# Attention on row tiles of TensorE: rows replicated by matmuls instead of through DRAM, two-bank instructions, new opening order

## The chip, the cores and the metric

The kernel runs on all 8 cores of one Trainium2 chip. Each core computes one batch element with the same program and its own input; nothing passes between cores. The metric is the device time in microseconds of the slowest core. The profile shows one execution, on the slowest core of that execution.

## What is computed

x has shape (8, 512, 128), so each core has 512 tokens of 128 features, in float32. Three layers follow one another, each on a layer norm of x:

```python
x = x + 0.5 * ffn(layernorm(x))
x = x + attention(layernorm(x))
x = x + 0.5 * ffn(layernorm(x))
```

`ffn` is a shared gated unit (128 wide) plus a mixture of 16 experts (64 wide), of which each token takes the best two by the softmax of router logits: silu(gate) * up, weighted, then down. `attention` has 16 heads of 8 features, with rotary positions and a position-dependent scale on queries and keys, a causal mask, softmax over keys with the row's maximum subtracted, and an output projection.

## The kernel before

The 512 tokens are two halves of 256 (h = 0, 1), each two tiles of 128. All engines run programs written out by hand, one call after another; semaphores order them, and the lists at the end of each engine's block set what comes when. PSUM has 8 banks of 512 float32 columns; `claim` waits until a bank's former use has been read.

The feed-forward layers run as n = 0, 1 (first layer) and n = 2, 3 (last layer), one per half. Nine chunks of up and gate weights in five units (`gate_up`, `other_up`, helper line 342) are multiplied in float32r as high and low parts, three matmuls for each product. w_up comes by DMA; ScalarE rounds it (`up_high`, L925), VectorE or POOL makes the low part (`up_low`). The router goes from `logits` (L315) over VectorE (L1188 to L281) to `weights_t` (L323) and `spread_weights` (L333). `ffn_down` (L367) is float32; a float32 matmul is shown as two instructions.

Attention takes the 16 heads in four groups of four. Queries and keys are projected (L376), rotated on VectorE (`rotate`, L1258 and L1259, then L1265) and split into three bfloat16 parts (`split`). The 72 rows of products of a head (3 x 3 parts of 8 features), plus two rows for the negated maximum, are stacked by DMA: the parts are written to DRAM (`part_out`, L748) and read back, replicated, into `qk_st` (`stack_rows`, L751 and L949). Rows 64 to 127 of these tiles are zeroed first (L851, L1318), and all 128 rows are used. `max_scores` gives scores by query row (L407; in the first half the mask by a further matmul, L410). VectorE takes the maxima (L1297; in the second half L1300, with the mask added there). POOL splits a maximum into two parts, `max_t` (L418) turns them, ScalarE copies them, and for most groups a DMA puts them into the rows of the queries; for two groups a further matmul (L436) adds them. `scores` (L433) computes the transposed scores less the maximum; ScalarE takes exp of one bank at a time (L986), POOL zeroes what the mask excludes (`keep`, L820), and `values` (L454) multiplies with the values in four column tiles of 32, in float32. `turn` (L464), `normalise`, `heads_t` (L471), `project` (L478) and `attended` finish a half. `keep_warm` (L485) is filler: matmuls whose results nobody reads. TensorE's list has 8 + 3 of them in the opening and 17 + 3 between the first layer and attention.

In the first layer's list the first half's projections stand among the last units. DMA issues are nearly all on SyncE's queue, in the order x half 0, `first`, w_up unit 0, x half 1, `selectors`, w_up units 1 to 4, `downs`, `late`.

Of the kernel before, what the change touches and what calls it, by code (L numbers as in the profile page):

```python
# [14 lines left out]
ALU = mybir.AluOpType  # L15
# [30 lines left out]
MAXIMA_BY_PE = [(0, 0), (1, 3)]  # L46
# [4 lines left out]
NPART = 3  # L51
SROWS = NPART * NPART * DH
MPARTS = 2
KROWS = SROWS + MPARTS
PAD_ROWS = slice(P // 2, P)
DRAM_PARTS = NPART + NPART + NPART - 1


STACKS_SP = [[(0, 0), (0, 2), (1, 1)], [(eight, cc) for eight in range(2) for cc in range(NPART)]]
STACKS_ACT = [(0, 1), (1, 0), (1, 2)]  # L60


NGRP, GH = 4, 4

E_UNITS = [[[(0, 0, 0), (1, 0, 256)], [(2, 0, 0), (3, 0, 256)], [(hh, 1, hh * P) for hh in range(GH)]],
           [[(hh, 0, 0), (hh, 1, 256)] for hh in range(GH)] +
           [[(0, 2, 0), (1, 2, 256)], [(2, 2, 0), (3, 2, 256)], [(hh, 3, hh * P) for hh in range(GH)]]]
E_AT = [{(hh, j): (u, c) for u, parts in enumerate(us) for hh, j, c in parts} for us in E_UNITS]
NEU = [len(us) for us in E_UNITS]
DIAG = [[u for u, parts in enumerate(us) if parts[0][1] >= 2 * h] for h, us in enumerate(E_UNITS)]  # L70
NDIAG = [len(d) for d in DIAG]

M_UNITS = [[[(hh, 0, hh * P) for hh in range(GH)], [(0, 1, 0), (1, 1, 256)], [(2, 1, 0), (3, 1, 256)]],
           [[(hh, i, 0)] for hh in range(GH) for i in (1, 0)]]
NMU = [len(us) for us in M_UNITS]

PACKS = {"first": (F32, [("ident", P), ("wg", NE), ("rank", HT * NE)]),
         "selectors": (BF16, [("ident_bf", P), ("sel", NPAIR * P), ("pick", GH * P), ("mask_bf", P)]),
         "downs": (F32, [("w_down", NCH * D)]),
         "late": (F32, [(n, D) for n in ("wq", "wqs", "wk", "wks", "wv", "wo", "b_v", "b_o")] +  # L80
                       [(n, 1) for n in ("b_q", "b_qs", "b_k", "b_ks")] +
                       [(n, SEQ) for n in ("cos_q", "sin_q", "cos_k", "sin_k", "mask_add")])}


def build(nc, t, out):
    with ExitStack() as ctx:
# [11 lines left out]
        for pack, (dt, parts) in PACKS.items():  # L98
# [6 lines left out]
        c["pick"] = c["pick"].rearrange("p (h f) -> p h f", f=P)  # L105
# [42 lines left out]
        parts = [sb(f"parts{h}", [P, 2, NPART, HALF], BF16) for h in range(NHALF)]  # L148
        qk_st = [sb(f"qk_st{h}", [P, 2, NH, HALF], BF16) for h in range(NHALF)]
        q_st, k_st = [s[:, 0] for s in qk_st], [s[:, 1] for s in qk_st]  # L150
        v_aug = [sb(f"v_aug{h}", [P, HT, NH, 32]) for h in range(NHALF)]
        dump = sb("dump", [P, 2, SEQ], BF16)
        row_max = [sb(f"row_max{h}", [P, HT, NH]) for h in range(NHALF)]
        neg_max = [sb(f"neg_max{h}", [P, HT, NH]) for h in range(NHALF)]
        m_parts = [sb(f"m_parts{h}", [P, NGRP, HT, MPARTS, GH], BF16) for h in range(NHALF)]
        m_t = [sb(f"m_t{h}", [P, NGRP, HALF], BF16) for h in range(NHALF)]
        probs_a = sb("probs_a", [P, NGRP * NEU[0], SEQ])
        probs_b = sb("probs_b", [P, 2 * NEU[1], SEQ])

        up_whole = probs_b[:].rearrange("p u s -> p (u s)")[:, 0:NCH * 2 * P].rearrange("p (c h f) -> p c h f", c=NCH, h=2)  # L160
        o_sb = sb("o_sb", [P, 2, HALF])
        inv = sb("inv", [P, NHALF, NGRP, HT, GH])
        attn = [sb(f"attn{h}", [P, HT, D]) for h in range(NHALF)]
        attn_t = [sb(f"attn_t{h}", [P, HALF]) for h in range(NHALF)]

        ps = ctx.enter_context(nc.psum_tensor("ps", [P, 8, 512], F32))

        parts_dram = [nc.dram_tensor(f"parts_scratch{h}", [DRAM_PARTS, P, HALF], BF16).ap() for h in range(NHALF)]


        s_x = sems("s_x", NHALF)
        s_first, s_sel, s_downs, s_late, s_one_rows, s_out = (
            sem(n) for n in ("s_first", "s_sel", "s_downs", "s_late", "s_one_rows", "s_out"))
        s_up = sems("s_up", NU)
        s_written = sems("s_written", NHALF)
        s_stack = [sems(f"s_stack{h}_", 2) for h in range(NHALF)]
        s_max_rows = [sems(f"s_max_rows{h}_", NGRP) for h in range(NHALF)]

# [1340 lines left out]
```

## Time and profile before

| what | value |
|---|---|
| time, 3 runs | 131.42, 131.18, 130.29 us; median 131.18 us |
| the profiled execution's own time | 128.65 us |
| its span, first to last instruction, slowest core | 126.9 us (cores 122.6 to 126.9 us) |
| instructions | 2817, of which 998 TensorE matmul instructions |
| moved by DMA | 8.32 MB |

The time is longer than the span: it holds what lies around the instructions too. Busy time of TensorE (PE) includes modelled ends of pipelined matmuls, so from the start of one to the start of the next is what one costs. PEld is weight loads, which overlap.

### The profile page before, as it was taken

The numbers are of one execution on the slowest core, as the hardware profiler recorded it, in microseconds if no ns is written. First come the engines' busy times: TensorE is split into PE (matmuls) and PEld (weight loads), VectorE is DVE, ScalarE is ACT, GpSimd is POOL, SyncE is SP. The second block draws the span as 40 slices with busy tenths as digits, with TensorE's granted clock in tenths as the row PEclk, the third lists the DMA queues.
The fourth block names the chain that finished last, engine by engine and source line by source line (L and its number), as shares of the span: only waits on it lengthen the run. The fifth ranks groups of instructions, "written<-read, shape, count | busy, mean of one in ns | idle before, by whom it ended". The sixth has DMA issues, their size and how long they took to land.

```text
span 126.9 us, 2817 instructions; the slowest of 8 cores (122.6 to 126.9 us)
## 1 busy us (share of the span) xinstructions
PE 112.0 (88%) x998; PEld 92.7 (73%) x998; DVE 85.6 (67%) x261; ACT 60.9 (48%) x132; POOL 51.6 (41%) x98
## 2 busy tenths in 40 slices
PE   0977999999999994876099999999999999999991
PEld 0966997999779993753066568577658979898890
DVE  5355898845479728999079789976105868894741
ACT  4106944745650010017204959697984936891100
POOL 7926980726395120034502860625521518800000
PEclk9999999999999999999958999999999999999999
DMA  3699970000000547636720000000000000000011
GB/s 79 166 265 310 333 250 8 0 0 0 0 5 0 165 121 178 186 120 129 134 53 1 3 6 1 5 1 0 5 0 0 0 5 0 3 0 0 5 41 41
DMA packets 5397, 8.32 MB, mean 66 GB/s; under 512 B 532, under 2 KB 3908, under 8 KB 5252
## 3 DMA queue, kind: packets, MB, share of 16 engines
q1 hardware_dynamic: 4660, 7.29, 21.0%
q10 hardware_dynamic: 724, 0.85, 2.5%
q8 instruction: 8, 0.13, 0.5%
q14 instruction: 5, 0.04, 0.1%
HBM read 6.81 MB, written 1.31 MB: 64 GB/s over the span
## 4 chain that ended last, share of the span: by engine, by line
PE 78%; DMA 12%; DVE 3%; SPq 3%; ACT 1%; issue 1%
PE ps L342 23%; PE ps L367 14%; PE ps L454 8%; PE ps L433 7%; PE ps L407 6%; DMA qk_st<-parts_scratch 6%; DMA probs_b<-in_w_up 5%; PE ps L333 4%; PE ps L485 4%; PE ps L376 3%; PE ps L315 2%; DMA parts_scratch<-parts 2%; PE ps L464 2%; PE ps L436 1%; PE ps L307 1%; SPq L751 1%
## 5 line engine op out<-in xcount | busy, mean ns | idle before, releaser
L342 PE MATMUL ps<-xf_parts,up_parts 128*128 128x256 f32 x216 | 32.3, 303 | 0.0
L342 PEld LDWEIGHTS ps<-xf_parts,up_parts 128*128 128x128 f32 x216 | 29.0, 203 | 1.3 <-issue 1.1
L1300 DVE CUSTOM_DVE_ANT_0 dump<-ps,c_late 128x512 bf16<-128x512 f32 (+1 forms) x32 | 18.3, 620 | 5.0 <-PE ps L407 4.8
L407 PE MATMUL ps<-qk_st 128*128 128x256 bf16 (+1 forms) x96 | 14.3, 276 | 6.0 <-DMA qk_st<-parts_scratch 6.0
L367 PE MATMUL ps<-c_downs,hid 128*128 128x128 f32 x144 | 18.3, 279 | 0.0
L367 PEld LDWEIGHTS ps<-c_downs,hid 128*128 128x128 f32 x144 | 16.9, 192 | 0.9 <-issue 0.6
L811 POOL TENSOR_TENSOR hid<-product,spread 128x512 f32<-128x512 f32 x10 | 13.0, 1313 | 7.0 <-ACT spread L967 5.9
L407 PEld LDWEIGHTS ps<-qk_st 128*128 128x128 bf16 x96 | 9.0, 104 | 9.0 <-issue 6.9
L986 ACT ACTIVATE probs_b<-ps 128x512 f32<-128x512 f32 x28 | 14.4, 590 | 2.2 <-PE ps L433 1.6
L433 PE MATMUL ps<-qk_st 128*128 128x256 bf16 (+1 forms) x96 | 14.0, 256 | 0.6 <-ACT m_t L980 0.6
L1231 DVE TENSOR_TENSOR product<-ps,act 128x512 f32<-128x512 f32 x16 | 10.8, 687 | 3.3 <-PE ps L342 3.1
L485 PE MATMUL ps<-c_first 128*128 128x128 f32 x62 | 10.1, 329 | 3.4 <-DMA c_first<-in_first 3.4
L975 ACT ACTIVATE act<-ps 128x512 f32<-128x512 f32 (+1 forms) x20 | 10.0, 558 | 4.6 <-PE ps L342 2.8
L485 PEld LDWEIGHTS ps<-c_first 128*128 128x128 f32 x62 | 9.5, 241 | 3.4 <-DMA c_first<-in_first 3.4
L980 ACT COPY m_t<-ps 8x256 bf16<-8x256 bf16 x8 | 2.9, 357 | 16.7 <-PE ps L418 16.7
L433 PEld LDWEIGHTS ps<-qk_st 128*128 128x128 bf16 x96 | 8.0, 98 | 3.6 <-ACT probs_b L986 1.0
L820 POOL TENSOR_SCALAR_AFFINE_SELECT probs_b<-probs_b 128x256 f32<-128x256 f32 (+1 forms) x12 | 5.8, 485 | 11.2 <-ACT probs_b L986 10.7
L1163 DVE TENSOR_SCALAR xn<-x_all,mv,rstd 128x128 f32<-128x128 f32 x12 | 5.5, 499 | 6.4 <-POOL rstd L836 6.4
L828 POOL TENSOR_SCALAR neg_max<-row_max 128x8 f32<-128x8 f32 x8 | 1.9, 237 | 18.9 <-DVE row_max L1297 11.4
L454 PE MATMUL ps<-probs_b,v_aug 128*32 128x256 f32 (+1 forms) x128 | 7.7, 358 | 0.1
L967 ACT COPY spread<-ps 128x512 f32<-128x512 f32 x10 | 5.8, 592 | 4.0 <-PE ps L333 4.0
L931 ACT COPY xf<-ps 128x256 f32<-128x256 f32 x6 | 2.2, 371 | 11.1 <-PE ps L307 11.1
(95 smaller groups left out, 182.2 us busy)
## 6 DMA issues: line engine op xcount, KB each, us to landing
c_late<-in_late SPq DMA_DIRECT2D x1, 1794.0 KB, 13.6
qk_st<-parts_scratch SPq DMA_DIRECT2D x9, 192.0 KB
probs_b<-in_w_up SPq DMA_DIRECT2D x4, 256.0 KB, 7.6
parts_scratch<-parts SPq DMA_DIRECT2D x6, 128.0 KB, 2.0
c_downs<-in_downs SPq DMA_DIRECT2D x1, 576.0 KB, 9.1
qk_st<-parts_scratch ACTq DMA_DIRECT2D x3, 192.0 KB
c_selectors<-in_selectors SPq DMA_DIRECT2D x1, 448.0 KB, 5.6
x_all<-in_x SPq DMA_DIRECT2D x2, 128.0 KB, 3.4
```

Source lines behind the costliest of these rows:

```text
L342: last = mm(bank[:, i * HALF:(i + 1) * HALF], up_parts[a][:, ch, side, :], xf_parts[n][:, b, :], start=(e == 0), stop=(e == len(UP_TERMS) ...
L367: last = mm(bank_of["ffn_out", n][:, i * P:(i + 1) * P], hid[:, k % HID_SLOTS, j * HALF + i * P:j * HALF + (i + 1) * P], c["w_down"][:, ch ...
L407: last = mm(bank[:, col + kh * HALF:col + kh * HALF + n], q_st[h][:, head, i * P:(i + 1) * P], k_st[kh][:, head, 0:n], start=True, stop=True)
L433: last = mm(at, k_st[j // 2][:, g * GH + hh, j % 2 * P:(j % 2 + 1) * P], q_st[h][:, g * GH + hh, q0:HALF], start=True, stop=not by_pe)
L454: last = mm(bank[32 * hh:32 * hh + 32, q0:HALF], v_aug[kh][:, j % 2, g * GH + hh, :], prob(h, g, u)[:, col:col + HALF - q0], start=(j == 0 ...
L485: mm(bank[:, 0:P], ident[:], ident[:], start=True, stop=True)
L811: nc.gpsimd.tensor_tensor(hid[:, k % HID_SLOTS, :], product[:, k % PRODUCT_SLOTS, :], spread[:, place % SPREAD_SLOTS, :], ALU.mult).then_i ...
L820: nc.gpsimd.affine_select(out=blocks, in_=blocks, compare_op=ALU.is_ge, fill=0.0, base=0, pattern=[[0, n], [1, P]], channel_multiplier=-1) ...
L975: nc.scalar.activation(act[:, k % ACT_SLOTS, 0:w], bank_of["gate", n, u][:, 0:w], ACT.Silu).then_inc(s_act, 1)
L986: nc.scalar.activation(prob(h, g, u), bank_of["scores", h, g, u], ACT.Exp).then_inc(s_p, 1)
L1231: v.tensor_tensor(out, bank_of["up", n, u][:, 0:w], act[:, k % ACT_SLOTS, 0:w], ALU.mult).then_inc(s_prod, 1)
L1300: v.tensor_tensor_reduce(out=dump[:, place % 2, 0:w], in0=bank[:, 0:w], in1=c["mask_add"][:, SEQ - w:SEQ], scale=1.0, scalar=LOWEST, op0=A ...
```

## The change

Queries and keys stay in a layout in which each group of four heads has its 32 partitions (`strip`), 8 rows to a head. After rotation they are rounded to float32r (`high`, ScalarE) and the rest is kept (`low`, VectorE): two parts instead of three. `select` replicates rows on TensorE by matmuls with 0/1 matrices into the order of the products (three terms of 8 rows a head and two rows of ones, 26 of 32 rows), one bank a group, and ScalarE (six times) or VectorE (twice) copies that to `stacked`. A head then has 32 partitions, and four heads lie in four row tiles. `max_scores` and `scores` run two heads (s = 0, 1) in two row tiles into two neighbouring banks; masks are added on TensorE in both halves by matmuls of 32 columns. The maxima enter by `less_maximum`, which adds them to the queries' rows on TensorE, ScalarE copying the result to `q_less`; no DMA is in it. VectorE's maxima (negated) and ScalarE's exponentials read two banks in one instruction of up to 1024 elements, and `keep` takes 4 x 128 elements at a time.

DRAM scratch, `stack_rows`, the zeroing of padding, `max_t` and the filler between first layer and attention go. The constants are split into `late` and `rows` (biases, cosines and sines, permuted), and `mask_add` and `pick` go. In the opening w_up unit 1 is issued before x half 1, and `selectors` after all w_up; matmuls on zeros (`warm_rows`: 6 and 3 rounds of four matmuls with 32 rows, and 8 rounds of two with 64 rows) come ahead of the wait for the first constants. The lists of all engines are reordered, in the last layer slightly.

```diff
-NPART = 3
-SROWS = NPART * NPART * DH
...
+ROWS = P // 4
+TERMS = {"q": ((0, (0, 1)), (1, (2,))), "k": ((0, (0, 2)), (1, (1,)))}
+MROWS, MPARTS = 3 * DH, 2
...
+            def turned_mask(bank):
+                bank = claim(bank, "mask")
+                pe.wait_ge(s_sel, 16)
+                for b in range(GH):
+                    for g in range(NGRP):
+                        last = mm(bank[strip(g), b * P:(b + 1) * P], c["mask_bf"][:, b * ROWS:(b + 1) * ROWS], c["ident_bf"],
+                                  start=(b == 0), stop=(b == GH - 1), skip_group_check=True)
+                last.then_inc(s_mask, 1)
...
+            def select(h, p, banks):
+                for s in range(2):
+                    claim(banks[s], "rows", h, 2 * p + s)
+                if h == 0 and p == 0:
+                    pe.wait_ge(s_rounded, 6)
+                    pe.wait_ge(s_ones_bf, 1)
+                if p == 0:
+                    pe.wait_ge(s_lo, h + 1)
+                for w in range(2):
+                    for part in range(2):
+                        for s in range(2):
+                            g = 2 * p + s
+                            mm(ps[:, banks[s], w * HALF:(w + 1) * HALF], rounded[strip(g), 1 + 2 * w + part, :],
+                               halves[h][strip(g), part, w, :], start=(w == 0 and part == 0), stop=(w == 0 and part == 1),
+                               skip_group_check=True)
+                for s in range(2):
+                    g = 2 * p + s
+                    last = mm(ps[:, banks[s], HALF:2 * HALF], one_rows[strip(g)].rearrange("p h r -> p (h r)"), ones_bf[strip(g), :],
+                              start=False, stop=True, skip_group_check=True)
+                last.then_inc(s_sel_rows, 1)
...
+            def max_scores(h, g, p, i, bank):
+                two = claim_two(bank, "max_scores", h, g, p, i)
+                if p == 0 and i == 0:
+                    if h == 0 and g == 0:
+                        pe.wait_ge(s_mask_t, 1)
+                        pe.wait_ge(s_eye, 2)
+                    pe.wait_ge(s_stack[h][g], 1)
+                for at in ((0, 1) if h == 0 else (i,)):
+                    col = P * at if h == 0 else 0
+                    w = (2 * h + at + 1) * P
                     for kh in range(h + 1):
                         n = min(w - kh * HALF, HALF)
...
+                        for s in range(2):
+                            rows = strip(2 * p + s)
+                            mm(two[:, s, col + kh * HALF:col + kh * HALF + n], stacked[h][rows, g, at * P:(at + 1) * P],
+                               stacked[kh][rows, g, HALF:HALF + n], start=(col == 0 and kh == 0), stop=False,
+                               skip_group_check=True)
+                for at in ((0, 1) if h == 0 else (i,)):
+                    diag = 2 * P * at if h == 0 else (2 + at) * P
+                    for b in range(GH):
+                        for s in range(2):
+                            rows = strip(2 * p + s)
+                            last = mm(two[:, s, diag + b * ROWS:diag + (b + 1) * ROWS], mask_t[rows, b, :],
+                                      eye_bf[rows, :], start=False, stop=True, skip_group_check=True)
...
+            def less_maximum(h, g, bank):
+                bank = claim(bank, "less", h, g)
+                mm(bank[:, 0:HALF], rounded[:, 0, :], stacked[h][:, g, 0:HALF], start=True, stop=False, skip_group_check=True)
                 pe.wait_ge(s_mp, group(h, g) + 1)
                 for i in range(HT):
...
+                    last = mm(bank[:, i * P:(i + 1) * P], m_parts[h][:, g, i, :], c["ident_bf"], start=False, stop=True,
+                              skip_group_check=True)
+                last.then_inc(s_less_ps, 1)
+            def scores(h, g, side, p, bank):
+                two = claim_two(bank, "scores", h, g, side, p)
+                if side == 0 and p == 0:
+                    pe.wait_ge(s_less, group(h, g) + 1)
+                for j in (2 * side, 2 * side + 1):
                     q0 = max(j - 2 * h, 0) * P
...
+                    col = E_COLS[h][j]
+                    for s in range(2):
+                        rows = strip(2 * p + s)
+                        last = mm(two[:, s, col:col + HALF - q0],
+                                  stacked[side][rows, g, HALF + j % 2 * P:HALF + (j % 2 + 1) * P],
+                                  q_less[rows, g, q0:HALF], start=True, stop=True)
...
+            pe.wait_ge(s_warm, 2)
+            warm_rows(6, P // 4)
+            warm_rows(8, P // 2)
+            warm_rows(3, P // 4)
...
+            select(0, 0, banks=(2, 6))
+            select(0, 1, banks=(7, 3))
+            max_scores(0, 0, 0, 0, bank=4)
+            max_scores(0, 0, 1, 0, bank=0)
+            features(3, bank=2)
+            max_scores(0, 1, 0, 0, bank=6)
+            max_scores(0, 1, 1, 0, bank=4)
+            max_scores(0, 2, 0, 0, bank=2)
+            queries(1, bank=0)
+            max_scores(0, 2, 1, 0, bank=6)
...
+            sp.dma_start(packs["rows"][:], t["rows"].rearrange("(d h) w -> h d w", h=NH)).then_inc(s_rows, 16)
...
+            def high(h):
+                sc.wait_ge(s_rot, 5 * h + 5)
+                nc.scalar.copy(halves[h][:, 0], rotated[:]).then_inc(s_hi, 1)
+            def stack(h, g):
+                sc.wait_ge(s_sel_rows, 2 * h + g // 2 + 1)
+                nc.scalar.copy(stacked[h][:, g, :], bank_of["rows", h, g]).then_inc(s_stack[h][g], 1)
...
+            def exps(h, g, side, p):
+                sc.wait_ge(s_sc, e_place(h, g, side, p) + 1)
+                if h and g >= 2 and side == 0 and p == 0:
                     sc.wait_ge(s_pv, group(h, g - 2) + 1)
...
+                w = E_WIDTH[h][side]
+                nc.scalar.activation(probs(h, g, side)[:, 2 * p:2 * p + 2, 0:w], bank_of["scores", h, g, side, p][:, :, 0:w],
+                                     ACT.Exp).then_inc(s_p, 1)
...
+            def add_rotated(h):
+                dve.wait_ge(s_rot, 5 * h + 4)
+                if h:
+                    dve.wait_ge(s_hi, h)
+                    dve.wait_ge(s_lo, h)
+                v.tensor_tensor(rotated[:], rot_a[:], rot_b[:], ALU.add).then_inc(s_rot, 1)
+            def low(h):
+                dve.wait_ge(s_hi, h + 1)
+                v.tensor_tensor(halves[h][:, 1], rotated[:], halves[h][:, 0].bitcast(F32), ALU.subtract).then_inc(s_lo, 1)
+            def stack(h, g):
+                dve.wait_ge(s_sel_rows, 2 * h + g // 2 + 1)
+                v.tensor_copy(stacked[h][:, g, :], bank_of["rows", h, g]).then_inc(s_stack[h][g], 1)
...
+                    v.tensor_reduce(out[:, 0], two[:, :, 0:P], AX.X, ALU.max, negate=True)
+                    v.tensor_reduce(out[:, 1], two[:, :, P:P + HALF], AX.X, ALU.max, negate=True).then_inc(s_max, 1)
+                    v.tensor_reduce(out[:, i], two[:, :, 0:(3 + i) * P], AX.X, ALU.max, negate=True).then_inc(s_max, 1)
```

## Rows read from the trace of the kernel before

**Rows 1.** The page: its first line, and busy time of each engine.
```profile
span 126.9 us, 2817 instructions; the slowest of 8 cores (122.6 to 126.9 us)
...
PE 112.0 (88%) x998; PEld 92.7 (73%) x998; DVE 85.6 (67%) x261; ACT 60.9 (48%) x132; POOL 51.6 (41%) x98
```

**Rows 2.** Busy time of each engine by stage; the header names the columns.
```profile
core 4: us, PE busy (x) PEld busy (x) DVE busy (x) ACT busy (x) POOL busy (x), PEclk, DMA share, GB/s
3.30:11.30 8.00, 6.53 (x28) 5.94 (x28) 3.29 (x14) 1.98 (x5) 4.74 (x4) 1.00 0.84 228
18.00:42.00 24.00, 24.00 (x185) 20.96 (x185) 17.31 (x48) 11.63 (x24) 11.80 (x17) 1.00 0.04 12
42.00:63.70 21.70, 14.39 (x143) 12.20 (x142) 14.73 (x37) 4.18 (x8) 5.37 (x17) 1.00 0.60 146
63.70:98.10 34.40, 34.27 (x403) 23.40 (x403) 23.36 (x89) 23.72 (x53) 13.16 (x34) 0.95 0.03 6
98.10:126.90 28.80, 26.08 (x210) 23.59 (x208) 18.92 (x55) 13.47 (x30) 7.92 (x12) 1.00 0.04 11
...
63.70:72.00 8.30, 8.30 (x74) 5.18 (x74) 7.05 (x26) 3.78 (x9) 2.73 (x8) 0.79 0.08 19
```

**Rows 3.** Chain of waits, 42 to 70 us: start, length (us), what.
```profile
42.18 3.80 PE ps L485 x34
...
53.16 2.09 DMA parts_scratch<-parts
...
56.47 7.09 DMA qk_st<-parts_scratch
```

**Rows 4.** Chain of waits, 0 to 45 us.
```profile
3.23 6.33 DMA probs_b<-in_w_up
...
11.55 6.55 PE ps L342 x36
...
26.82 3.59 PE ps L342 x30
...
33.53 1.06 PE ps L376 x4
...
37.52 4.21 PE ps L367 x36
```

**Rows 5.** Timeline, POOL and VectorE: start, length (us), engine, line, operation, tiles, count.
```profile
1.01 5.31 POOL L851 MEMSET qk_st<- 64x2048 f32 x3
...
17.64 0.19 DVE L281 TENSOR_TENSOR cw_parts<-cw_rest,cw_parts 128x32 bf16<-128x32 f32 x1
...
37.84 2.17 DVE L1265 TENSOR_TENSOR rot_a<-rot_a,rot_b 128x256 f32<-128x256 f32 x2
...
42.20 0.42 DVE L1246 SCALAR_TENSOR_TENSOR x_all<-ps,x_all 128x256 f32<-128x256 f32 x1
...
44.73 0.61 DVE L1163 TENSOR_SCALAR xn<-x_all,mv,rstd 128x128 f32<-128x128 f32 x2 [0.88 <-POOL rstd L836]
```

**Rows 6.** Groups by line and shape: count, then busy us, mean ns, idle before.
```profile
L986 ACT ACTIVATE probs_b<-ps 128x512 f32<-128x512 f32 x28 | 14.4, 590 | 2.2 <-PE ps L433 1.6 <-PE ps L436 0.6
...
L1297 DVE TENSOR_REDUCE row_max<-ps 128x2 f32<-128x512 f32 x8 | 5.1, 681 | 0.0
...
L1231 DVE TENSOR_TENSOR hid<-ps,act 128x256 f32<-128x256 f32 x4 | 1.7, 423 | 0.9 <-ACT act L975 0.9
```

**Rows 7.** Chain of waits, 66 to 100 us.
```profile
67.42 0.79 PE ps L454 x16
...
74.03 0.22 PE ps L464 x2
...
75.73 0.37 PE ps L464 x2
...
79.09 1.00 PE ps L454 x16
```

**Rows 8.** Timeline of TensorE, first half's max_scores, 51 us.
```profile
51.07 0.22 PE L407 MATMUL ps<-qk_st 128*128 128x128 bf16 x1
51.13 0.22 PE L410 MATMUL ps<-c_selectors 128*128 128x128 bf16 x1
```

More of the change, by code:

```diff
@@ L651, in _ @@
-            scores(1, 3, 4, bank=6)
-            scores(1, 3, 5, bank=1)
-            values(1, 2, 1)
-            scores(1, 3, 6, bank=4)
-            values(1, 3, 0, bank=2)
-            features(4, bank=0)
-            turn(1, 1, bank=7)
+            select(0, 0, banks=(2, 6))
[5 more added lines that the diff above has]
+            max_scores(0, 1, 1, 0, bank=4)
@@ new lines, in _ @@
+            select(1, 0, banks=(0, 1))
+            less_maximum(0, 3, bank=6)
+            scores(0, 1, 0, 1, bank=4)
+            select(1, 1, banks=(2, 3))
+            max_scores(1, 0, 0, 0, bank=0)
+            values(0, 0, 0, bank=7)
+            max_scores(1, 0, 0, 1, bank=4)
+            values(0, 1, 0, bank=6)
+            max_scores(1, 0, 1, 0, bank=2)
+            max_scores(1, 0, 1, 1, bank=0)
+            scores(0, 2, 0, 0, bank=6)
+            max_scores(1, 1, 0, 0, bank=4)
+            max_scores(1, 1, 0, 1, bank=2)
@@ new lines, in _ @@
+            scores(0, 2, 0, 1, bank=6)
+            scores(0, 3, 0, 0, bank=0)
+            max_scores(1, 1, 1, 0, bank=6)
+            less_maximum(1, 0, bank=4)
+            turn(0, 0, bank=5)
+            max_scores(1, 1, 1, 1, bank=0)
+            scores(0, 3, 0, 1, bank=2)
+            values(0, 2, 0, bank=4)
+            scores(1, 0, 0, 0, bank=6)
+            max_scores(1, 2, 0, 0, bank=2)
+            turn(0, 1, bank=4)
+            max_scores(1, 2, 0, 1, bank=0)
+            values(0, 3, 0, bank=5)
@@ new lines, in _ @@
+            max_scores(1, 2, 1, 0, bank=6)
+            scores(1, 0, 0, 1, bank=2)
+            less_maximum(1, 1, bank=5)
+            scores(1, 0, 1, 0, bank=0)
+            scores(1, 0, 1, 1, bank=6)
+            max_scores(1, 2, 1, 1, bank=2)
+            values(1, 0, 0, bank=4)
+            max_scores(1, 3, 0, 0, bank=0)
+            scores(1, 1, 0, 0, bank=6)
+            scores(1, 1, 0, 1, bank=2)
+            values(1, 0, 1)
+            less_maximum(1, 2, bank=5)
+            scores(1, 1, 1, 0, bank=0)
@@ new lines, in _ @@
+            max_scores(1, 3, 0, 1, bank=6)
+            scores(1, 1, 1, 1, bank=2)
+            max_scores(1, 3, 1, 0, bank=0)
+            turn(0, 2, bank=5)
+            scores(1, 2, 0, 0, bank=6)
+            max_scores(1, 3, 1, 1, bank=2)
+            turn(0, 3, bank=4)
+            scores(1, 2, 0, 1, bank=0)
+            values(1, 1, 0, bank=5)
+            scores(1, 2, 1, 0, bank=6)
+            scores(1, 2, 1, 1, bank=2)
+            heads_t(0, bank=4)
+            less_maximum(1, 3, bank=0)
@@ L658, in _ @@
+            values(1, 1, 1)
+            project(0, bank=1)
+            scores(1, 3, 0, 0, bank=6)
+            values(1, 2, 0, bank=4)
+            scores(1, 3, 0, 1, bank=2)
+            scores(1, 3, 1, 0, bank=0)
+            scores(1, 3, 1, 1, bank=6)
+            values(1, 2, 1)
+            turn(1, 0, bank=5)
+            turn(1, 1, bank=2)
+            features(4, bank=3)
+            values(1, 3, 0, bank=0)
+            turn(1, 2, bank=1)
+            logits(2, bank=2)
             values(1, 3, 1)
-            logits(2, bank=6)
```

884 lines of the change are left out of this document (349 added, 535 removed).

## The prediction

> **What bounds the kernel now.** I read the page first, for the span (126.9 us on core 4) and the engines' shares: TensorE is busy 88% of the span, VectorE 67%, the others less [rows 1]. That share is an average, so the second view is the table of stages [rows 2]. The reader is to see three kinds of stretch in it. From 18.0 to 42.0 us, and in most of the time from 98.1 us on, TensorE works without a gap on the feed-forward layers. From 63.7 to 98.1 us, the main part of attention, it is again busy nearly all the time, with VectorE and ScalarE at about 23.5 us of 34.4. Between them, from 42.0 to 63.7 us, it computes 14.4 us by the busy column, but the third view, the chain of waits [rows 3], shows what that is worth: 3.80 us are the filler of line 485, and the way to the second half's stacks runs over rotating, splitting, a 2.09 us transfer to DRAM and a 7.09 us one back. The first half's part of attention lies beside this and doesn't shorten it. The last view is the chain through the opening [rows 4]: the first logits wait for a ScalarE copy (L931) that stands behind the conversion of the second weight chunk, whose DMA lands at 9.56 us. The next 36 matmuls take 6.55 us, 182 ns each, where 30 equal ones later take 3.59 us, 120 ns each: the engine starts at the lower of its two levels, 1.2 GHz, though the clock column prints 1.00 there too [rows 2].
>
> **The opening.** The second weight chunk is issued fourth, before x's second half, and no longer sixth, with 576 KB less ahead of it (448 KB of selectors, 128 KB of x). At the 228 GB/s of that stretch [rows 2] this is 2.5 us. POOL's work before the first inverse root, 5.31 us of memsets [rows 5], shrinks to some 4 us, an estimate from the same memsets by size, worth up to 1.4 us. I take 1.5 to 2 us for the logits. The new matmuls on zeros before the first DMA can bring the clock up early; if so, the 36 matmuls save up to 36 x 62 ns = 2.2 us. Both gains don't reach the end whole. The router on VectorE, up to L281, ends at 17.83 us [rows 5] and TensorE's transpose follows it. The new order puts fewer matmuls ahead of that transpose (30 gate/up matmuls, formerly 36) and norm_rest(1) into VectorE's chain before it. So the transpose comes 2 us earlier, with 6 x 0.12 = 0.7 us less done and a features call more (0.2 us); the 16 small matmuls of turned_mask hide in that wait. From there TensorE's work is the same, and it is full up to 42 us. Net -1.5 us; bounds 0 (weights arrive no earlier) and -3.5.
>
> **The gap.** The DRAM route goes: writes, reads, the rows of maxima by DMA, most of the splitting and 20 filler matmuls. In its place stand one add, one ScalarE rounding copy, one subtract, `select` on TensorE and four PSUM copies. Queries and keys of the first half are projected inside the feed-forward layer (the first at 33.53 us [rows 4]), so rotate, add, high and low run under its last 3 us (L367 at 0.11 us a matmul), and select starts about when it ends. If POOL's multiplications slow the add as they did L1265 (2.17 us for two, up to 40.0 us [rows 5]) it is up to 1.5 us late; then TensorE idles so long. TensorE therefore starts attention at once, and what counts is how long all of attention is.
>
> **TensorE in the new attention**, from the end of the first layer to gate_up(2, 0), today 42.18 to 98.1 us, 56.0 us:
> - Float32r matmuls on 32 rows come in pairs, on two row groups and two banks: 48 pairs in max_scores, 48 in scores, 16 in select, 112 in all. I price a pair at 0.12 us, one L342 matmul of 256 columns with its 128-column weights [rows 4]: 13.4 us. No row has a row tile. The nearest are the column tiles of values (L454): 16 instructions, the two passes each of 8 float32 matmuls, in 0.79 us, 49 ns each [rows 7], where one such pass of 128 columns over the whole array takes 0.11 us (L367 [rows 4]). Four tiles overlap there, so I take overlap; bounds 0.11 us, and 0.24 us a pair without any.
> - The masks: 8 units of 16 and 16 units of 8 matmuls of only 32 columns, 256, in 128 pairs, where before 32 matmuls did it (L410). Each still loads 128 columns of weights. In lines 407 and 410 a bfloat16 matmul of 128 columns follows the last by 0.055 us [rows 8]. I take that for a pair, 7.0 us; bounds half of it, and 0.11 us a pair, 14.1 us.
> - less_maximum 8 x (0.12 + 0.11) = 1.8; select's bfloat16 part 4 x 0.11 = 0.4; values as before, 8 x 0.79 + 4 x 1.00 = 10.3 [rows 7]; eight turns at 0.22 = 1.8; second projections (L376 1.06 each [rows 4]), features, heads_t, project, logits 4.2.
> - That is 38.9 us. Between row-tiled, column-tiled and full matmuls the order changes 49 times. A turn takes 0.22 us after other whole-array work and 0.37 us after values [rows 7]: up to 0.15 us. At 0.07 us each, as most changes are between milder neighbours, 3.4 us; bounds 0 and 7. Sum 42.3 us, against 56.0 us.
>
> Idle time comes on top, since the first-half stage is VectorE's. Residual, norm and norm_rest take it 3.1 us, from 42.20 to 45.34 us today [rows 5], before the first maxima, and low(0) ahead of them some 0.5 us. A PSUM operation costs it 0.42 us for 256 elements and 0.68 us for 512 [rows 6], thus 0.95 us for 768 and 1.21 us for 1024 in one two-bank instruction: 8 x 1.10 = 8.8 us for the first half's maxima, with rotate(1), add and low between them, 3.4 us. TensorE can't issue the last first-half unit until maxima have freed its banks, some 10 us after the start, with 8.7 us of work done; then select(1) waits for low(1) at about 15.6 us with little else to do, 3 us idle. With other waits I take 5 us; bounds 2 and 15. The second half is no longer VectorE's: its 16 maxima cost 8 x 0.95 + 8 x 1.21 = 17.3 us in some 30. ScalarE takes 0.59 us for 512 elements [rows 6] and by its slope 0.81 for 768 and 1.03 for 1024, so the exponentials go from 40 x 0.59 = 23.6 us to 16 x 0.81 + 8 x 1.03 = 21.2; with stacks, copies and outputs it has some 28 us of work from its first exponential at +12 and ends at +40. It is hardly slower than TensorE. Attention takes 42.3 + 5 = 47.3 us, 8.7 us less.
>
> **A rule against it.** In rows 8 a matmul costs no more than its columns or its weights; by that a mask pair is 0.055 us, 7.0 us in all. The Trainium skill, TensorEngine Tiling (Array Packing), section Performance Considerations, puts about 60 cycles on each matmul however few its columns are, and warns against splitting a dimension that is small already; an estimate by this page is 256 x 25 ns = 6.4 us for the masks, by which the sum would be 0.6 us lower.
>
> **The second layer** keeps its 28.8 us [rows 2]; its reordering is worth 0, within 1 us either way, since the work is TensorE's own and unchanged.
>
> **Sum**: -1.5 - 8.7 = -10.2 us on the profiled span, 116.7 us. I round the gain to 10.0 us, as the parts are no finer. That execution took 128.65 us, 1.75 us around the span; the median of the three runs, 131.18 us, is 2.5 us above it. 131.18 - 10.0 = 121.2 us.
>
> **Rivals.**
> - Pairs don't overlap (slower). If the second tile's load or matmul queues behind the first, each pair costs double: +13.4 and +7.0 us, less some 3 us of idle time that it fills: 121.2 + 17.4 = 138.6 us. Its place is max_scores, scores and select; it decides from 41 ns more per pair (240 pairs, 10 us). For it: no row shows two row tiles at once. Against: values' overlap. Chance 0.10. On this the Trainium skill, TensorE: Matmul & The Clock Gate, Part 3, says that loads overlap running matmuls only when the row groups differ, which they do here; the L454 rows, on column groups, agree with 49 ns.
> - The clock. From 63.7 to 72 us it was granted at 0.79 [rows 2], after a stretch in which TensorE computed for two thirds of the time and much of it filler; that loses 8.3 x 0.21 = 1.7 us. The new first-half stage has gaps too and uses half the rows. One to four such losses: 123 to 128 us. Chance 0.16; all of attention at 1.2 GHz would add over 20 us, 0.02.
> - Stalls pile up: two banks are claimed at a time, so only three or four units are in flight and each engine waits for the slowest, with three engines at 37 to 42 us of work. With idle time of 10 to 15 us, 126 to 131 us. Chance 0.12.
> - Cheap masks: at half my price -3.5 us, and the opening whole, -2: 113 to 117 us, where ScalarE's 40 us and its tail set the floor. Chance 0.12.
> - The gap isn't saved, because the 1 MB of biases and cosines lands late and rotate waits. Against: today all weights are there early, as the DMA share from 18 us on is 0.04 [rows 2], and the first rotate comes after 33 us. Chance 0.02, 131 us.
>
> **How the numbers follow.** My forecast, 117 to 125 us by itself, has 0.46. The range leaves out the unoverlapped pairs and the case of the clock low throughout: 113 to 132 us. About 1% is what a measurement of this kernel can tell from no change. Slower: 0.10 + 0.02 and 0.02 from the end of the stall case, 0.14; within 1%: 0.05; faster 0.81.
>
> **What would show it.** In the profile after: two matmuls of a pair start within some 10 ns and the next pair 0.12 us on; mask pairs are 0.055 us apart; the clock stays full between 40 and 90 us; L342's matmuls follow at 120 ns from the first; no DMA after 25 us but the results; gate_up(2, 0) at 88 us; VectorE's last maxima near 38 us after the start of select. The forecast is wrong if a pair takes 0.16 us or more, or if idle time in attention exceeds 10 us.

## The result and the profile after

| | kernel before | changed kernel |
|---|---|---|
| time, 4 runs each, same chip | 130.74 us (128.94 to 131.42) | 136.63 us (135.66 to 137.72) |
| ratio, 95% interval | | 1.049 (1.040 to 1.058) |
| profiled span, slowest core | 126.9 us, core 4 | 134.5 us, core 1 |
| first layer's last down matmul starts | 41.46 us | 40.90 us |
| last layer's first gate matmul starts | 97.31 us | 104.96 us |
| attention, the difference of these two | 55.85 us (52.2 to 55.9 over the cores) | 64.06 us (62.7 to 65.3) |

Ratios, here and below, leave out executions that lie over 1.5% above the fastest of their kernel or in which one die lagged behind the other at a lower clock, so they can differ a little from the ratio of the medians, and where none is given too few were left.

The changed kernel is slower by 5%, where 8% faster was forecast. The two profiled spans differ by 7.6 us: -0.6 up to the end of the first layer, +8.2 in attention, 0.0 in the last layer. So the question is attention alone.

The page of the changed kernel, to be held against [rows 1]: first line, busy time, and TensorE's granted clock in 40 slices of 3.4 us each.

```profile
span 134.5 us, 3245 instructions; the slowest of 8 cores (131.5 to 134.5 us)
...
PE 125.9 (94%) x1268; PEld 100.4 (75%) x1268; DVE 77.0 (57%) x206; ACT 66.3 (49%) x125; POOL 46.5 (35%) x89
...
PEclk9998699999999955555555555555599999999999
```

TensorE is busier than before, 94% against 88%, and that is not good news: the last row prints a 5 in 15 neighbouring slices. The table of stages of the same core says it in numbers; its columns are those of [rows 2].

```profile
core 1: us, PE busy (x) PEld busy (x) DVE busy (x) ACT busy (x) POOL busy (x), PEclk, DMA share, GB/s
5.80:12.60 6.80, 4.09 (x35) 3.79 (x33) 3.78 (x16) 3.06 (x10) 3.12 (x10) 1.00 0.97 267
12.60:16.00 3.40, 3.40 (x19) 3.40 (x17) 3.12 (x16) 1.82 (x3) 1.28 (x1) 0.50 1.06 276
16.00:40.80 24.80, 24.80 (x211) 22.51 (x210) 14.43 (x40) 14.32 (x29) 13.23 (x17) 1.00 0.12 30
40.80:46.70 5.90, 5.17 (x127) 4.40 (x126) 4.55 (x15) 2.42 (x5) 1.70 (x4) 1.00 0.01 3
46.70:98.00 51.30, 50.25 (x527) 34.37 (x527) 28.11 (x44) 24.52 (x38) 12.39 (x29) 0.50 0.01 2
98.00:105.00 7.00, 7.00 (x97) 4.39 (x97) 3.81 (x19) 4.64 (x8) 2.42 (x4) 1.00 0.01 1
105.00:134.50 29.50, 26.80 (x217) 24.36 (x214) 17.30 (x54) 14.05 (x31) 7.74 (x12) 1.00 0.03 10
```

From 46.7 to 98.0 us TensorE is granted 1.2 GHz, although it is busy for 50.25 of these 51.3 us. Before, attention's slowest core had one such stretch of 3.4 us (the 0.79 in [rows 2]). It is so on every core of the changed kernel: the clock falls between 42.9 and 46.7 us, and 44 to 55 us of attention are at half. The mean clocks, core by core:

```profile
core 0: 131.9 us, clock 0.819
core 1: 134.5 us, clock 0.797
...
core 6: 132.9 us, clock 0.820
```

What half the clock does to one kind of work shows in the chain of waits. The 16 column-tiled matmuls of `values` (now L491) are unchanged code; they took 0.79 and 1.00 us in [rows 7]:

```profile
92.97 1.86 PE ps L491 x16
...
96.53 1.44 PE ps L491 x16
...
100.69 0.79 PE ps L491 x16
...
102.42 1.00 PE ps L491 x16
```

The first two lie before 98 us, the last two after it. The engine is never idle for long, and each piece costs up to 1.9 times its price. That is why "busy" alone misleads here.

The groups by shape, 46.7 to 98 us, show which engines the two-bank instructions load:

```profile
L1285 DVE TENSOR_REDUCE neg_max<-ps 128x2 f32<-128x1024 f32 x8 | 9.8, 1222 | 7.0 <-PE ps L449 7.0
...
L1285 DVE TENSOR_REDUCE neg_max<-ps 128x2 f32<-128x768 f32 x8 | 7.6, 955 | 5.4 <-PE ps L449 5.4
...
L979 ACT ACTIVATE probs_a<-ps 128x768 f32<-128x768 f32 x8 | 6.2, 809 | 4.3 <-PE ps L472 4.3
```

VectorE's 1.22 and 0.96 us and ScalarE's 0.81 us are within 0.01 us of the priced values (1.21, 0.95, 0.81). Both engines then wait for TensorE (idle columns at the right): neither is the bound.

### The profile page after: what moved, and what is told of

The parts are those of the page before. It is cut to its first block, busy times and chain, and to the rows that moved or that the text cites. A ratio compares the mean times of both kernels' runs of the same rounds, so it can differ in the third digit from the quotient of the medians.

```text
span 134.5 us, 3245 instructions; the slowest of 8 cores (131.5 to 134.5 us)
## 1 busy us (share of the span) xinstructions
PE 125.9 (94%) x1268; PEld 100.4 (75%) x1268; DVE 77.0 (57%) x206; ACT 66.3 (49%) x125; POOL 46.5 (35%) x89
## 4 chain that ended last, share of the span: by engine, by line
PE 84%; ACT 4%; DMA 4%; issue 2%; DVE 2%; SPq 1%; POOL 1%; DVEq 0%
PE ps L341 22%; PE ps L366 12%; PE ps L491 12%; PE ps L441 9%; PE ps L472 6%; DMA probs_b<-in_w_up 4%; PE ps L375 4%; PE ps L332 3%; PE ps L501 3%; PE ps L449 2%; PE ps L456 2%; ACT probs_a L979 2%; PE ps L312 1%; PE ps L304 1%; PE ps L459 1%
## 5 line engine op out<-in xcount | busy, mean ns | idle before, releaser
L1285 DVE TENSOR_REDUCE neg_max<-ps 128x2 f32<-128x768 f32 (+1 forms) x16 | 17.1, 1089 | 12.4 <-PE ps L449 12.4
L979 ACT ACTIVATE probs_b<-ps 128x1024 f32<-128x1024 f32 (+1 forms) x16 | 14.4, 919 | 8.0 <-PE ps L472 8.0
L441 PE MATMUL ps<-stacked 32*128 32x256 f32 (+1 forms) x96 | 16.2, 432 | 1.1 <-ACT probs_a L979 0.9
L441 PEld LDWEIGHTS ps<-stacked 32*128 32x128 f32 x96 | 11.2, 283 | 5.6 <-issue 3.8
L472 PE MATMUL ps<-q_less,stacked 32*128 32x256 f32 (+1 forms) x96 | 12.2, 430 | 0.0
L787 POOL TENSOR_SCALAR_AFFINE_SELECT probs_b<-probs_b 128x512 f32<-128x512 f32 x8 | 5.1, 634 | 17.9 <-ACT probs_b L979 17.8
L472 PEld LDWEIGHTS ps<-q_less,stacked 32*128 32x128 f32 x96 | 8.6, 286 | 3.4 <-issue 2.5
L491 PE MATMUL ps<-probs_b,v_aug 128*32 128x256 f32 (+1 forms) x128 | 10.7, 470 | 0.0
L449 PE MATMUL ps<-eye_bf,mask_t 32*128 32x32 bf16 x256 | 8.5, 189 | 0.0
L979 ACT ACTIVATE probs_a<-ps 128x768 f32<-128x768 f32 x8 | 6.2, 809 | 4.3 <-PE ps L472 4.3
L449 PEld LDWEIGHTS ps<-eye_bf,mask_t 32*128 32x128 bf16 x256 | 6.0, 109 | 1.2
```

Of the source, the lines that this page charges most:

```text
L441: mm(two[:, s, col + kh * HALF:col + kh * HALF + n], stacked[h][rows, g, at * P:(at + 1) * P], stacked[kh][rows, g, HALF:HALF + n], start= ...
L449: last = mm(two[:, s, diag + b * ROWS:diag + (b + 1) * ROWS], mask_t[rows, b, :], eye_bf[rows, :], start=False, stop=True, skip_group_chec ...
L472: last = mm(two[:, s, col:col + HALF - q0], stacked[side][rows, g, HALF + j % 2 * P:HALF + (j % 2 + 1) * P], q_less[rows, g, q0:HALF], sta ...
L491: last = mm(bank[32 * hh:32 * hh + 32, q0:HALF], v_aug[kh][:, j % 2, g * GH + hh, :], probs(h, g, kh)[:, hh, col:col + HALF - q0], start=( ...
L787: nc.gpsimd.affine_select(out=blocks, in_=blocks, compare_op=ALU.is_ge, fill=0.0, base=0, pattern=[[0, 4], [1, P]], channel_multiplier=-1) ...
L979: nc.scalar.activation(probs(h, g, side)[:, 2 * p:2 * p + 2, 0:w], bank_of["scores", h, g, side, p][:, :, 0:w], ACT.Exp).then_inc(s_p, 1)
```

## The experiments

Theory A (rows): the clock falls because scores on row tiles of 32 rows, at most two tiles at a time, leave half or more of TensorE's 128 rows without work, however busy the engine is. Rivals: B (waits), the short gaps around 42 to 47 us pull it down; C (masks), the 256 tiny mask matmuls do. All times below stand beside runs of the kernel before on the same chip, whose medians were 128.7 to 129.8 us.

**Fewer rows in the kernel before.** Its scores use 128 rows, of which rows 74 to 127 hold zeros. Taking rows away changes neither the number of instructions nor the columns.

```diff
-q_st[h][:, head, i * P:(i + 1) * P],
-k_st[kh][:, head, 0:n], start=True, stop=True)
+q_st[h][0:KROWS, head, i * P:(i + 1) * P],
+k_st[kh][0:KROWS, head, 0:n], start=True, stop=True)
```

The same in `scores`; 74 rows, and in a second kernel 32.

> The kernel before, with the same matmuls cut from 128 rows to the 74 that hold data; nothing computed changes. Theory A: a weaker form of the run on 32 rows, the clock at half in part of 64 to 98 us, 131 to 150 us. Theories B and C: 130.7 us within 1.5%.

> The kernel before, with the matmuls of its max_scores and scores cut from 128 rows to the first 32 (part of the products is left out); their count, columns and places are the same. Theory A (the clock falls in the changed kernel because its matmuls leave most rows of the array unused): the clock is granted at half through most of 64 to 98 us, and the time rises by 10 to 30 us over 130.7. Theory B (it falls because TensorE has to wait between units) and theory C (it falls because of the 256 short mask matmuls): within 1.5% of 130.7 us, and the clock as before.

With 74 rows: 135.49 us, ratio 1.051 (1.034 to 1.069). With 32 rows: 167.25 us, ratio 1.300 (1.279 to 1.321). That is 38 us more, above the 10 to 30 that were expected. No other edit of this study costs so much, and nothing is added. The slowest core of the 32-row kernel, by stage:

```profile
core 1: us, PE busy (x) PEld busy (x) DVE busy (x) ACT busy (x) POOL busy (x), PEclk, DMA share, GB/s
41.00:53.10 12.10, 9.59 (x75) 8.54 (x73) 8.51 (x29) 0.37 (x1) 1.43 (x2) 1.00 0.55 139
53.10:135.00 81.90, 81.30 (x472) 39.02 (x471) 31.53 (x98) 29.36 (x60) 17.14 (x49) 0.50 0.09 23
135.00:165.00 30.00, 27.29 (x219) 24.77 (x219) 19.55 (x58) 13.53 (x31) 7.92 (x12) 1.00 0.04 10
```

TensorE is busy for 81.3 of 81.9 us, so there are no gaps to blame, and it is granted 1.2 GHz throughout. Ahead of that stretch it does wait (busy for 9.59 us of 12.10), but it waits there in the kernel before too, where the clock stays up (core 4, [rows 2], 42.0 us on). With 74 rows seven cores were at half for 17 to 20 us of attention and one for 6.8 us; that one's span was 125.3 us, the others' 131.6 to 133.4:

```profile
core 1: 132.8 us, clock 0.910
core 2: 125.3 us, clock 0.959
```

So zeros count for nothing as values, but the rows that carry them count for the clock. A matmul over 74 rows is no row tile, so the loss doesn't need the tiling itself. This speaks for A and against B; C can't be at work, since this kernel's masks are whole-array matmuls.

**The masks.** One kernel of the changed version has no mask matmuls in `max_scores` (the maximum is then taken over excluded keys too; later stages still zero them), a second puts one whole-array matmul per bank in their place, as the kernel before has it. The second:

```diff
-for b in range(GH):
-    for s in range(2):
-        rows = strip(2 * p + s)
-        last = mm(two[:, s, diag + b * ROWS:diag + (b + 1) * ROWS], mask_t[rows, b, :],
-                  eye_bf[rows, :], start=False, stop=True, skip_group_check=True)
+for s in range(2):
+    last = mm(two[:, s, diag:diag + P], ident_bf[:], c["mask_bf"][:], start=False, stop=True,
+              skip_group_check=True)
```

> The changed kernel without the 256 mask matmuls (scores aren't masked before the maxima). Theory C: the clock holds, and the time falls by 15 us or more, to 115 to 122 us. Theory A: the clock still falls, since the other row-tiled matmuls stay; the time falls only by the masks' own share, 128 pairs x 27 ns = 3.5 us, to 132 to 135 us. Theory B: the clock falls at least as early, same time as by A.

> The changed kernel with the masks added by 64 matmuls of 128 rows and 128 columns instead of 256 of 32 rows and 32 columns; the result is the same. TensorE time for masks at full clock about the same (64 x 0.055 = 3.5 us against 128 pairs x 25 ns = 3.2 us) plus up to 3 us for changes between tiling modes. Theory A (unused rows): more of the array is in use, so the clock comes back earlier or is lost for less than the 51 us (core 1) of the changed kernel; time 124 to 134 us. Theory B (waits): no change, 135 to 139 us.

Without masks: 132.11 us (131.21 to 133.02), attention 59.4 to 59.7 us on all cores, and the clock is at half for 44 to 48 us of it. That is some 4 us less than with masks, whose matmuls take 7.1 us in the changed kernel; the clock falls all the same. C falls. With whole-array masks the clock fell later on four of the eight cores (at 53 to 60 us), but one core lost it for 58 us, and the time was 140.06 us (138.52 to 141.59), above what A was to give (124 to 134). A later fall is a weak sign for A; by itself this run settles nothing.

**Fillers over all rows.** `filler` is a bfloat16 matmul of 256 columns over 128 rows, whose result the next matmul overwrites. It is put at the head of each `max_scores` and `scores` call, 48 in all.

```diff
+def filler(at, count):
+    for _ in range(count):
+        mm(at, ident_bf[:], c["sel"][:, 0:2, :].rearrange("p c f -> p (c f)"), start=True, stop=True, skip_group_check=True)
...
 two = claim_two(bank, "max_scores", h, g, p, i)
+filler(two[:, 0, 0:HALF], 2)
```

> The changed kernel with two filler matmuls (bfloat16, 128 rows, 256 columns, result overwritten by the unit itself) at the head of each of the 48 max_scores and scores calls. At full clock they cost 48 x 2 x 0.11 = 10.6 us of TensorE. Theory A: rows and columns in use rise, the clock holds for more of attention than now (where it is at half for 51 us), and the time is 125 to 136 us though work was added. Theory B: the waits are the same or shorter, so this could help as well, less. Theory C, or no effect on the clock: all of it runs at half clock, +20 us, 150 to 158 us.

> The changed kernel with four fillers a call instead of two (21 us at full clock). Theory A: the clock holds on all eight cores; attention takes 61.1 us (two fillers at full clock) + 10.5 = 71.6 us, and back to no filler this gives 50.5 us, which would be the changed attention's length had the clock held. Theory B: the clock is lost as with two, and attention takes over 75 us.

> As the run with whole-array masks, plus one filler matmul (128 rows, 256 columns) at the head of each of the 48 max_scores and scores calls, 5.3 us at full clock. Theory A: the clock holds on most cores or all, time 124 to 130 us, so at or below the kernel before. Theory B: the clock falls in the first-half stage as in the changed kernel, 138 to 146 us.

> The changed kernel with two fillers only in the 16 first-half max_scores and scores calls (3.5 us at full clock). It asks whether one early loss of the clock decides for all of attention. Theory A, activity at each time: the clock holds through the first-half stage (to about 55 us) and then falls in the second half's calls, between 55 and 70 us; time 132 to 138 us. Theory B (the long waits of the first-half stage trigger it, and a clock once kept stays): it holds to the end, 120 to 125 us.

Four fillers a call hold the clock on all 8 cores: the page of that kernel shows the full clock in all but two slices of the opening, and attention takes 71.02 us on each core, to 0.02 us. The time is 143.02 us (142.91 to 143.12), ratio 1.110 (1.099 to 1.120), as 192 fillers cost more than the clock returns.

```profile
PEclk9996899999999999999999999999999999999999
```

With two a call the clock holds through attention on four cores, whose attention takes 61.1 us. The others lose it at 66 to 70 us for 20 to 55 us; the slowest core decides, so the time was 156.75 us (154.02 to 175.31). Cores of that run:

```profile
core 4: 152.3 us, clock 0.820
core 5: 144.6 us, clock 0.870
core 6: 129.4 us, clock 1.000
core 7: 129.7 us, clock 0.998
```

One program, 23 us between two cores, and only the clock differs: this is an amount of filler on the edge. One filler a call with whole-array masks is on it too, 152.49 us (150.83 to 154.22), five cores with an attention of 59.8 us and three with 69 to 80. Both times miss what theory A was to give (125 to 136 and 124 to 130 us): the amount of filler that holds the clock on every core was underestimated. And A doesn't tell the whole: once lost, with two fillers a call still running, the clock stayed at half for 20 us on one core and for 55 us on another, and why isn't shown. Two a call in the first half only gave 134.48 us (131.65 to 137.31): the clock held to 58 to 66 us and then fell, as the second half has none.

These kernels measure what attention costs at 2.4 GHz. From two to four fillers it grows from 61.1 to 71.0 us, 5.0 us for each filler a call; taken back to none, by the same slope, 51.2 us. The changed kernel's own cores agree: 44.4 us at half gave an attention of 62.7 us (core 6), 54.6 us gave 65.3 us (core 5), 0.26 us for each, which comes to 51.2 us for none. Both are extrapolations, and the 64-row kernel below shows that they are somewhat high.

**The opening.** In the changed kernel VectorE's `features_low(0)` stands behind `norm_stats(1)`, which waits for x's second half:

```profile
9.70 0.49 DVE L1129 BATCH_NORM_STATS2 stats<-x_all 128x6 f32<-128x128 f32 x2 [2.32 <-DMA x_all<-in_x]
10.33 0.25 DVE L1133 BATCH_NORM_AGGREGATE mv<-stats 128x2 f32<-128x6 f32 x2
10.61 0.17 DVE L1138 TENSOR_SCALAR var<-mv 128x2 f32<-128x2 f32 x1
10.69 0.42 DVE L1162 TENSOR_TENSOR xf_parts<-ps,xf_parts 128x256 fp32r<-128x256 f32 x1
```

and TensorE, whose logits do come early, waits for it; then the clock falls in the stretch after this gap:

```profile
8.99 0.62 PE ps L312 x4
9.61 1.73 issue
11.34 4.47 PE ps L341 x24
```

24 matmuls in 4.47 us are 186 ns each, about the 182 ns of [rows 4]: the warm-up's gain is lost again on this core. Two kernels test it, one with the order mended in the changed kernel, one with the new loads, warm matmuls and that order in the kernel before.

```diff
-norm_stats(1)
-with_eps(1)
 features_low(0)
 route_top(0)
+norm_stats(1)
+with_eps(1)
```

> The changed kernel with one move in VectorE's list: features_low(0) and route_top(0) ahead of norm_stats(1) and with_eps(1), so that they no longer stand behind the wait for x's second half. If that wait is what cost the opening its gain, gate_up(0, 0) starts at 9.6 to 10 us instead of 11.3 and the first layer ends 1 to 2 us earlier; time 134.5 to 135.8 us. If the gain is lost elsewhere (weights, router), within 0.5 us of the changed kernel's 136.6. The clock in attention is low in either case.

> The kernel before with the opening's changes only: warm-up matmuls on zeros before the first DMA lands, w_up unit 1 issued before x half 1, selectors after w_up, and features_low(0) and route_top(0) ahead of norm_stats(1). If the opening is worth what the cores of the changed kernel show (first layer's end at 38.6 to 40.9 us instead of 40.8 to 42.7), the time is 1 to 2.5 us below 129.7; if the router or the weights set the first layer's end anyway, within 0.5 us.

The mended opening starts the gate matmuls at 8.9 to 10.2 us (10.1 to 11.3 without it) and ends the first layer at 38.6 to 39.9 us (38.6 to 40.9). The time stays: 137.0 us (135.84 to 144.02), ratio 1.059 (1.048 to 1.069) to the kernel before, as attention's clock falls all the same. In the kernel before, the gate matmuls start at 9.3 us in place of 11.2, and the first layer ends at 40.6 to 41.7 us (40.8 to 42.7): 129.01 us against 129.79, ratio 0.999 (0.994 to 1.004). Most of an early start is absorbed by the router, as the forecast had it: the chain of waits now runs over its steps on VectorE from 13.2 to 17.7 us. What is left doesn't show.

**64 rows.** Two heads in each of two row tiles of 64 rows. The first kernel only widens the rows, in the scores of both kinds and in the masks, so that each matmul adds the scores of two heads; what it computes is therefore wrong, and only its time is of use. The same line changes in all three places:

```diff
-rows = strip(2 * p + s)
+rows = slice(s * P // 2, (s + 1) * P // 2)
```

> The changed kernel with the row-tiled matmuls of max_scores and scores on two tiles of 64 rows instead of two of 32, the same instructions, columns and banks (each then adds a second head's products, so the scores aren't the reference's). Only the number of rows in use doubles. Theory A: the clock holds for much more of attention, or all of it, and attention (end of the first layer to gate_up(2, 0)) falls from 63 to 65 us to 51 to 56 us; time 121 to 130 us. Theory B: nothing changes, 136 to 138 us.

126.73 us (125.76 to 127.7) with the same instructions and columns: 10 us less than the changed kernel, and 3 us less than the kernel before on the same chip (129.79). Only the number of rows changed. The clock is at half for 7 to 17 us of attention. Two of its cores:

```profile
core 0: 119.8 us, clock 0.970
core 1: 124.1 us, clock 0.931
```

Core 0 had an attention of 50.6 us although the clock was at half for 6.8 us of it (core 4: 50.7 and 6.8), and at full clock its pieces take as long as those of the kernel with fillers: 0.37 to 0.45 us for four score matmuls, 0.11 us for eight mask matmuls. So the changed attention at 2.4 GHz is below 50.6 us; less 0.26 us for each of the 6.8, it is 48.8 us, again an estimate.

The second keeps the heads apart, by keys written twice with zeros in the other head's rows:

```diff
+k_pad = [sb(f"k_pad{h}", [P, NGRP, 2, HALF], F32R) for h in range(NHALF)]
...
-nc.scalar.copy(stacked[h][:, g, :], bank_of["rows", h, g])
+nc.scalar.copy(stacked[h][:, g, 0:HALF], rows[:, 0:HALF])
+for e in range(2):
+    nc.scalar.activation(k_pad[h][:, g, e, :], rows[:, HALF:2 * HALF], ACT.Identity, scale=c["own"][:, e:e + 1])
```

> The changed kernel with two row tiles of 64 rows in place of four of 32, made so that all scores are the reference's: keys are written twice, once with the rows of every second head multiplied by zero and once with the others (k_pad), so that a matmul over 64 rows gives one head's scores. That costs, in each of eight stacks, three copies of 256 columns where one of 512 stood: by the 373 ns of the 256-column copies on ScalarE in the changed kernel 3 x 0.37 - 0.6 = 0.5 us each, 3 us on ScalarE and 1 us on VectorE, of which one to two us can lie on the way to the first maxima, where ScalarE makes four stacks in a row. Heads of a pair are now s and 2 + s. Rows theory (the clock falls because the row tiles leave rows unused): as in the run with 64 rows and mixed heads, the clock is lost for 7 to 20 us only, attention is 52 to 57 us, the time 127 to 131 us, 6 to 10 us below the changed kernel and at or just under the kernel before. Rival (the good clock of that run came from something else in it): the clock is low for some 50 us again, attention 64 to 67 us, the time 136 to 139 us.

127.39 us (11 runs, 125.7 to 131.4) against 128.66 us for the kernel before (13 runs, 127.2 to 130.9): ratio 0.990 (0.982 to 0.999). It computes all that the kernel before does, and is the only such version here below both kernels, by about 1%, little more than the measurement can tell. Its slowest core by stage, columns as in [rows 2]:

```profile
40.00:44.50 4.50, 3.41 (x89) 2.95 (x87) 3.44 (x12) 4.18 (x13) 1.42 (x2) 1.00 0.02 4
44.50:65.00 20.50, 20.50 (x206) 15.05 (x206) 12.53 (x27) 8.95 (x18) 5.13 (x12) 0.50 0.01 2
65.00:94.40 29.40, 28.37 (x462) 20.03 (x454) 20.28 (x41) 20.99 (x33) 9.98 (x21) 1.00 0.01 2
94.40:124.00 29.60, 26.85 (x218) 24.37 (x214) 17.45 (x54) 14.05 (x31) 7.73 (x12) 1.00 0.03 10
```

The clock is at half for 20.5 us here and 6.8 to 20.5 us on the others, in place of 44 to 55. The core that lost least (3, 6.8 us) had an attention of 51.4 us and a span of 120.1 us. The rise that theory A asked for is there on every core. The price of the second copy of the keys is in its groups, VectorE's and ScalarE's:

```profile
L970 ACT ACTIVATE k_pad<-ps,c_late 128x256 fp32r<-128x256 f32 x12 | 5.2, 506 | 0.0
...
L1274 DVE TENSOR_SCALAR k_pad<-ps,c_late 128x256 fp32r<-128x256 f32 x4 | 1.7, 475 | 0.0
```

One scaled copy took ScalarE 506 ns, where the 373 ns of a plain copy were assumed; as neighbours overlap, the 12 took 5.2 us, 433 ns each.

Together: 128, 74 and 32 rows in the kernel before give 129, 135 and 167 us; tiles of 64 and of 32 rows, two at a time, in the changed one 127 and 137 us. A is shown from both sides. The changed scores are float32r and the earlier ones bfloat16, but the 64-row kernels keep float32r, so the type is not the cause. How the clock depends on rows between these values wasn't tried, nor whether `select`, the masks or `less_maximum` alone tip it in the 64-row kernel, which still loses it for a while between 42 and 65 us.

## Why the prediction was wrong

The step that failed is the rival "The clock": it was priced at "One to four such losses", 123 to 128 us, with 0.16, the sum had no term for it, and "all of attention at 1.2 GHz" got 0.02. I looked for the clock's cause in gaps ("The new first-half stage has gaps too") and named the unused rows only in passing. The runs put the cause there and not in gaps. The forecast's own check, "the clock stays full between 40 and 90 us", fails in the first row that one looks at. The rival's price for all of attention, "over 20 us", was too high: half the clock for 51 us cost some 13 to 15 us (64.1 less 51.2 or 48.8, both estimates; at least 13.5 by the 50.6 us of the 64-row kernel). Not everything slows with the clock: the 16 matmuls of `values` went from 0.79 to 1.44 us, but a pair of mask matmuls only from 25 to 27 ns. The working, point by point:

- **Sum.** Forecast for the profiled span 116.7 us, measured 134.5, a miss of 17.8 us. Attention is 16.9 of it (64.06 against 55.85 - 8.7 = 47.2): by the 51.2 us of the extrapolation about 12.9 for the clock and 4.0 for terms that were mis-sized, by the 50.6 us of the 64-row kernel at least 13.5 and at most 3.4. The opening is the other 0.9.
- **Pairs overlap.** Right. At full clock, in the kernel with four fillers, the chain of waits has four score matmuls, two pairs, in 0.37 to 0.44 us, and eight mask matmuls, four pairs, in 0.11 us:

```profile
71.20 0.38 PE ps L446 x4
71.57 0.11 PE ps L454 x8
71.68 0.31 PE ps L461
71.99 0.13 PE ps L464 x2
72.78 0.44 PE ps L446 x4
73.22 0.11 PE ps L454 x8
73.87 0.37 PE ps L478 x4
```

  The support that the prediction gives it is weaker than it says. The Trainium skill (TensorE: Matmul & The Clock Gate, Part 3) lets loads overlap running matmuls only when the row groups differ; the L454 rows can't agree with that, as their tiles share all rows. And matmuls over all 128 rows overlap their loads too: from 18 to 42 us loads are busy for 20.96 us of 24.00 and matmuls for all of it [rows 2], nearly all on the whole array. The measurement decides.

- **TensorE's work.** From each start to the next in that kernel (core 4), fillers apart, it is 45.2 us where 42.3 was priced. Scores and select, 112 pairs, take 19.2 us, 0.17 us a pair with the turn to the next kind, where 13.4 and part of the 3.4 us for turns stood; masks 5.5 us (priced 7.0), `values` 10.3 (10.3). So a pair costs less than the 0.24 us of no overlap, but more than the 0.16 us at which the forecast called itself wrong: this second step missed too, by 0.05 us a pair. All the work together missed by 2.9 us.
- **Idle time.** 51.2 - 45.2 = 6 us by the extrapolation, at most 5.4 by the 50.6 us of the 64-row kernel, where 5 stood. "Stalls pile up" didn't happen.
- **Masks.** Four pairs in 0.11 us are 27 ns a pair, half the price. The rule on about 60 cycles for each matmul (the Trainium skill, TensorEngine Tiling (Array Packing), Performance Considerations) gave, as an estimate, 25 ns for each of two, so it was nearer, but still twice too high for two row tiles that run at once.
- **Opening.** -1.5 us forecast, -0.6 on the slowest core, for the reason shown above; -1.8 to -3.0 us on cores 0, 3, 5 and 7, by the starts of the first layer's last down matmul, and -1.8 in the mean of the eight.
- **The gap and the last layer.** Both as forecast: no transfer or filler stands in the chain of waits between 42 and 98 us, select begins at 41.22 us, right after the first layer, and the last layer took 29.5 us against 29.6 on the same count.
- **VectorE and ScalarE.** Each instruction as priced. No row stood behind the slope for ScalarE; it measured 0.81 us for 768 elements.

Had the clock held, the kernel would have come to about 134.5 - 12.9 = 121.6 us of span or less, at least 5 us below the kernel before and half the forecast gain or more. So the direction hung on the clock alone, and one row of the trace before ([rows 2], 0.79) was the only hint of it.

## What to carry to other kernels

Row tiling can cost more by the clock than it saves in matmuls, if few rows work at a time and the clock is then granted at half: before packing small matmuls, ask how many of the 128 rows work at a time in the stage, and keep zeros in rows rather than rows unused. Read the granted clock of a stage beside its busy share, on all cores, because a stage at half clock looks like a well filled one. Fillers can hold the clock, but an amount on the edge fails on some cores, and the slowest one sets the time.

## What the runs showed of the hardware

- TensorE, busy for 81.3 of 81.9 us in an attention whose score matmuls use 32 rows, was granted 1.2 GHz all that time; with 128 rows, of which 54 hold zeros, the same instructions kept 2.4 GHz in attention but for 3.4 us (core 4). The Trainium skill (TensorE: Matmul & The Clock Gate, Part 1) lets the clock follow how busy the engine has been; with busy meaning that an instruction is in flight these traces don't agree, and the measurement decides: rows in use count.
- Two mask matmuls of 32 columns in two row tiles start within 1 ns of each other at 45.2 us, and the next two 25 ns later; at half clock the distance is 27 ns. The same part of the skill names about 25 ns as the least from start to start of a small matmul: the trace agrees for pairs, and two tiles share it.
